# Attention applied in 64-key halves of the TensorE array, with parts of the unit reordered

### What does this kernel compute?

```python
dsx = x.reshape(B, C, gh, GS, gw, GS).max(axis=(3, 5))          # one pooled vector for each window
sim = jnp.einsum('icd,jed->icje', dsx, dsx)                     # then two top_k: sim_score, sim_index
w = jax.nn.softmax(sim_score, axis=-1)
context = jnp.einsum('nk,nkpc->npc', w, xw[sim_index])          # k = 3 neighbours, p = 64, c = 96
q = xw @ Wq + bq;  k = context @ Wk + bk;  v = context @ Wv + bv
attn = jax.nn.softmax(jnp.einsum('npc,nqc->npq', q, k) * scale, axis=-1)
out = jnp.einsum('npq,nqc->npc', attn, v) + lepe                # lepe: depthwise 3x3 conv in the window
out = out @ Wp + bp                                             # and x = x + out
```

### Which lines change?

The application of the weights was eight matmuls of 128 keys by 128 queries. Each took two windows at once, with a block-diagonal d_at whose other blocks were zero. It is now sixteen matmuls of 64 keys by 64 queries, alternately on the lower and the upper 64 partitions of the array. Each output half has a bank of its own in p_o. So d_at holds no zeros; it has half the size, and one ScalarE copy of 128 partitions fills it where two of 64 did. To put windows j and j + 8 side by side in the values, the table holds its 128 windows in another order (own in top_windows), and the scores read their context and write their column accordingly. On VectorE the addition of the output and its statistics now come ahead of the maximum, and the two additions of neighbours come after the subtraction and after the reciprocal. On ScalarE the weighing is written at the head of a step instead of at the end of the step before. On GpSimd the gathers are issued one piece later than before, two of them ahead of the division and one behind it.

```diff
--- before.py
+++ after.py
@@ -304,8 +304,10 @@
                     for u in range(2):
 
                         pool.wait_ge(sim, (i * 2 + u) * Q + 1)
-                        nc.gpsimd.tensor_copy(own[:, u, :], pooled[:, bass.ds((i * 2 + u) * 128, 128)]
-                                              ).then_inc(own_ready, 1)
+                        nc.gpsimd.tensor_copy(
+                            own[:, u, :].rearrange("c (r j h) -> c r h j", r=8, h=2),
+                            pooled[:, bass.ds((i * 2 + u) * 128, 128)].rearrange("c (r h j) -> c r h j", r=8, h=2)
+                        ).then_inc(own_ready, 1)
 
             @block.tensor
             def _(pe):
@@ -581,7 +583,7 @@
         ex = k.sb("d_ex", [128, 2, 8, P])
         vt = k.sb("d_vt", [128, 2, 8, C])
 
-        at = k.sb("d_at", [128, 2, UW, P])
+        at = k.sb("d_at", [128, 2, 8, P])
         mix = k.sb("d_mix", [128, C, P])
         near_in = k.sb("d_near", [128, RING, ROW])
         every = k.sb("d_every", [128, T, QUARTERS, TOPK], U32)
@@ -758,10 +760,10 @@
 
                     wait(pe, centred, n - 1)
                     for v in range(UW):
-                        half, col = v // 2 % 2, 2 * (v // 4) + v % 2
+                        half, col, context = v % 2, 2 * (v % 8 // 2) + v // 8, 2 * (v % 8) + v // 8
                         mm = nc.tensor.matmul(p_s[k % 2][half * P:(half + 1) * P, col, :],
                                               tq[:, k % 2, v * P:(v + 1) * P],
-                                              windows(k, v, v + 1, side)[:, 0, :], start=True, stop=True)
+                                              windows(k, context, context + 1, side)[:, 0, :], start=True, stop=True)
                     mm.then_inc(scores, 1)
 
                 def turn(n, k):
@@ -779,10 +781,11 @@
                     pe.wait_ge(values_out, n * 2 + 2)
                     wait(pe, added, n)
                     for j in range(UW // 2):
-
-                        mm = nc.tensor.matmul(
-                            p_o[:, 2 * j:2 * j + 2, :, :].rearrange("c n r k -> c (n r k)"), vt[:, k % 2, j, :],
-                            at[:, k % 2, 2 * j:2 * j + 2, :].rearrange("p n s -> p (n s)"), start=True, stop=True)
+                        for half in range(2):
+                            keys = slice(half * P, (half + 1) * P)
+                            mm = nc.tensor.matmul(p_o[:, half * 8 + j, :, :].rearrange("c r k -> c (r k)"),
+                                                  vt[keys, k % 2, j, :], at[keys, k % 2, j, :],
+                                                  start=True, stop=True)
                     mm.then_inc(attended, 1)
 
                 def step(n, k, i, side, live):
@@ -846,12 +849,14 @@
                 act.wait_ge(spread, 1)
                 for e in range(TURNS):
                     keep(0, e, 0)
-                weigh(1, 0)
                 act.wait_ge(ones, 1)
                 set_current(0, 0)
 
                 def step(n, k, i, side, live):
                     more = list(turns(k, i))
+                    t, h = mixed(k, i)
+                    if t is not None and within(t):
+                        weigh(t, h)
                     if live(n + 2):
                         current = (side + (k + 2) // BODY) % 2
                         if (k + 2) % BODY == 0:
@@ -869,21 +874,14 @@
                             keep(i + 1, more[1], 1 - side)
                     if live(n):
                         act.wait_ge(turned, n + 1)
-                        for h in range(2):
-
-                            ins = nc.scalar.copy(at[h * P:(h + 1) * P, k % 2, h::2, :],
-                                                 p_a[h * P:(h + 1) * P, :, :].rearrange("p i (n s) -> p (i n) s", n=2))
-                        ins.then_inc(turned_out, 1)
+                        nc.scalar.copy(at[:, k % 2, :, :], p_a[:].rearrange("p i (n s) -> p (i n) s", n=2)
+                                       ).then_inc(turned_out, 1)
                     for e in more[2:]:
                         keep(i + 1, e, 1 - side)
                     if live(n + 1):
                         act.wait_ge(centred, n + 2)
                         e = ex[:, (k + 1) % 2, :, :]
                         nc.scalar.activation(e, e, ACT.Exp, scale=SCALE).then_inc(exped, 1)
-                    t, h = mixed((k + 1) % BODY, i + (k + 1) // BODY)
-                    if t is not None and within(t):
-                        weigh(t, h)
-
                     if k == 1 and (not isinstance(n, int) or 0 <= n < N - BODY):
                         set_current(i + 1, 1 - side)
 
@@ -891,7 +889,6 @@
 
             @block.vector
             def _(dve):
-                nc.vector.memset(at[:], 0.0)
                 nc.vector.memset(cx[C:C + 1, :, :, :], 1.0).then_inc(ones, 1)
                 for h in range(QUARTERS):
                     ins = nc.vector.tensor_scalar(every[:, :, h, :], nbr_i[:], float(QUARTERS), float(h),
@@ -923,15 +920,6 @@
                     m, s = n + 1, (k + 1) % 2
                     t, h = mixed(k, i)
                     mixes = t is not None and within(t)
-                    if mixes:
-                        add_near(t, h, 1)
-                    if live(m):
-                        dve.wait_ge(scores, m + 1)
-                        nc.vector.tensor_reduce(mx[:, s, :], p_s[s][:], AX.X, ALU.max).then_inc(maxed, 1)
-                        dve.wait_ge(maxed, m + 1)
-                        nc.vector.tensor_tensor(ex[:, s, :, :], p_s[s][:],
-                                                mx[:, s, :].unsqueeze(2).to_broadcast([128, 8, P]),
-                                                ALU.subtract).then_inc(centred, 1)
                     if live(n - 2):
                         o, q = n - 2, k - 2
                         half = q % UPR
@@ -947,13 +935,22 @@
                                 stats[:, o * 12 + e * 6:o * 12 + e * 6 + 6]
                             ins = nc.vector.bn_stats(st, rows[:, e * 4:e * 4 + 4, half * 128:half * 128 + 128])
                         ins.then_inc(x1_ready, 1)
+                    if live(m):
+                        dve.wait_ge(scores, m + 1)
+                        nc.vector.tensor_reduce(mx[:, s, :], p_s[s][:], AX.X, ALU.max).then_inc(maxed, 1)
+                        dve.wait_ge(maxed, m + 1)
+                        nc.vector.tensor_tensor(ex[:, s, :, :], p_s[s][:],
+                                                mx[:, s, :].unsqueeze(2).to_broadcast([128, 8, P]),
+                                                ALU.subtract).then_inc(centred, 1)
                     if mixes:
-                        add_near(t, h, 2)
+                        add_near(t, h, 1)
                     if live(m):
                         dve.wait_ge(exped, m + 1)
                         nc.vector.tensor_reduce(sm[:, s, :], ex[:, s, :, :], AX.X, ALU.add).then_inc(softmaxed, 1)
                         dve.wait_ge(softmaxed, m * 2 + 1)
                         nc.vector.reciprocal(rs[:, s, :], sm[:, s, :]).then_inc(softmaxed, 1)
+                    if mixes:
+                        add_near(t, h, 2)
 
                 units(step)(dve)
 
@@ -990,24 +987,22 @@
                 pool.wait_ge(every_set, 1)
                 for p in range(QUARTERS * TOPK):
                     gather(0, p // TOPK, p % TOPK)
-                for p in range(RING + 1):
+                for p in range(RING):
                     gather_ahead(1, p)
 
                 def step(n, k, i, side, live):
                     m, s = n + 1, (k + 1) % 2
                     t, h = mixed(k, i)
                     if t is not None:
-                        gather_ahead(t, h * TOPK + 5)
-                        gather_ahead(t, h * TOPK + 6)
+                        gather_ahead(t, h * TOPK + RING)
+                        gather_ahead(t, h * TOPK + RING + 1)
                     if live(m):
                         pool.wait_ge(softmaxed, m * 2 + 2)
                         nc.gpsimd.tensor_tensor(ex[:, s, :, :], ex[:, s, :, :],
                                                 rs[:, s, :].unsqueeze(2).to_broadcast([128, 8, P]),
                                                 ALU.mult).then_inc(p_ready, 1)
-                    if t is not None and h < QUARTERS - 1:
-                        gather_ahead(t, h * TOPK + 7)
-                    if k == FIRST + 3:
-                        gather_ahead(i + 2, RING)
+                    if t is not None:
+                        gather_ahead(t, h * TOPK + RING + 2)
 
                 units(step)(pool)
 
```

### What did one profiled run look like?

How to read it: one execution, slowest core, us unless ns; L and a number is a source line. 1 busy time by engine, 2 the same in 40 slices (tenths; PEclk the granted TensorE clock), 3 DMA queues, 4 the chain that set the end, 5 groups by cost and what they waited for, 6 DMA issues and landing times. The chain is left out here.

```text
span 11148.8 us, 140331 instructions
## 1 busy us (share of the span) xinstructions
PE 9684.3 (87%) x43298; PEld 5120.9 (46%) x43298; DVE 6961.8 (62%) x7455; ACT 5900.0 (53%) x7562; POOL 3274.9 (29%) x1956
## 2 busy tenths in 40 slices
PE   7266888886898898988999899979998999899999
PEld 2024666654777777776333344423332333333333
DVE  9995334343666666666333222269998999755555
ACT  7324454443555555555233222269897777655555
POOL 0000000000323333332000000057776777644444
PEclk8677878787999999999999999999999999999999
DMA  6604566665777777785999666644545777799999
GB/s 169 172 25 108 160 184 173 166 188 165 241 233 248 242 245 247 236 257 171 311 337 336 218 204 204 200 143 174 179 171 210 267 260 266 227 291 272 273 272 265
DMA packets 988690, 2427.22 MB, mean 218 GB/s; under 512 B 456050, under 2 KB 655762, under 8 KB 828690
## 3 DMA queue, kind: packets, MB, share of 16 engines
q1 hardware_dynamic: 523538, 1920.00, 55.5%
q0 software_dynamic: 69632, 402.69, 10.7%
q10 hardware_dynamic: 395264, 100.67, 4.1%
HBM read 1516.36 MB, written 906.76 MB: 217 GB/s over the span
## 5 line engine op out<-in xcount | busy, mean ns | idle before, releaser
L1576 POOL TENSOR_TENSOR s_db<-s_dl,s_ui 128x1024 f32<-128x1024 f32 x384 | 909.3, 2368 | 2089.6 <-DVE s_dl L1614 2089.6
L1570 POOL TENSOR_TENSOR s_acc<-s_yt,s_acc 128x1024 f32<-128x1024 f32 x384 | 908.0, 2365 | 504.8 <-DVE s_yt L1609 256.1
L1292 PE MATMUL v_pc<-v_xi,v_band 128*128 128x512 f32 x2304 | 993.4, 594 | 46.9 <-DVE v_band L1252 25.9
L1603 DVE TENSOR_TENSOR_SCAN s_hs<-s_da,s_hs,s_p_b 128x1024 f32<-128x1024 f32 x384 | 901.0, 2346 | 40.3 <-DVE s_p_b L1599 0.5
L1784 POOL TENSOR_TENSOR o_gt<-o_tn,o_zi 96x1024 f32<-96x1024 f32 x256 | 602.2, 2352 | 863.8 <-DVE o_tn L1767 862.2
L1464 PE MATMUL s_p_c<-s_xd,s_pick 128*128 128x512 f32 x1536 | 754.3, 614 | 16.4
L1464 PE MATMUL s_p_d<-s_xd,s_wdt 128*128 128x512 f32 x1536 | 737.0, 602 | 7.5 <-DVE s_dl L1614 5.8
L783 PE MATMUL d_p_o<-d_at,d_vt 128*96 128x128 f32 x4096 | 567.9, 299 | 188.5 <-DVE d_pr L943 173.7
L1292 PEld LDWEIGHTS v_pc<-v_xi,v_band 128*128 128x128 f32 x2304 | 436.9, 190 | 603.4 <-issue 603.4
L1765 DVE TENSOR_TENSOR o_tn<-o_p_y,o_rs 96x1024 f32<-96x1024 f32 x256 | 312.5, 1221 | 605.4 <-ACT o_rs L1741 605.4
L1144 DVE TENSOR_SCALAR p_xo<-p_px,p_bcur 96x1024 f32<-96x1024 f32 x256 | 327.7, 1280 | 577.1 <-PE p_pz L1114 566.8
(11 more groups left out here) (175 smaller groups left out, 20092.8 us busy)
## 6 DMA issues: line engine op xcount, KB each, us to landing
s_ui<-mid_u SPq DMA_DIRECT2D x384, 512.0 KB, 4.3
a_x<-in_x SPq DMA_DIRECT2D x128, 768.0 KB, 5.2
l_xr<-in_x SPq DMA_DIRECT2D x128, 768.0 KB, 7.4
mid_xg<-l_xn ACTq DMA_DIRECT2D x128, 768.0 KB, 7.3
mid_part<-l_xr POOLq DMA_DIRECT2D x128, 768.0 KB, 6.9
d_pr<-mid_part SPq DMA_DIRECT2D x128, 768.0 KB, 5.3
d_xw<-in_x SPq DMA_DIRECT2D x128, 768.0 KB, 5.4
mid_x<-d_pr SPq DMA_DIRECT2D x128, 768.0 KB, 7.6
```

The lines of the kernel that those rows point to most:

```text
L1292: mm = nc.tensor.matmul(pc[j % 2 * GROUPS + g][:], band[:, j % 2, dx, :], xi[:, j % SLOTS, t, b:b + 2, dx:dx + W], start=(dx == 0), stop=( ...
L1570: nc.gpsimd.tensor_tensor(to, yt[:, g, :], to, ALU.add).then_inc(added, 1)
L1576: nc.gpsimd.tensor_tensor(db[:, m, :], dl[:, m, :], ui[:, ss, gg, :], ALU.mult).then_inc(gained, 1)
L1603: nc.vector.tensor_tensor_scan(hs[:, m % 4, r], da[:, m % 2, r], p_b[:, r], hs[:, (m + 1) % 4, last:last + 1], ALU.mult, ALU.add).then_inc ...
```

### How long did it take before?

| | us |
|---|---|
| median of 3 runs (lowest, highest) | 11141.65 (11132.41, 11169.88) |
| profiled execution: own time, span | 11150.48, 11148.8 |
| TensorE busy | 9684.3 |
| VectorE busy | 6961.8 |
| ScalarE busy | 5900.0 |
| GpSimd busy | 3274.9 |

### Did it help?

The kernel now needs 1.0% more time.

| | before | after |
|---|---|---|
| median, us (lowest, highest) | 11141.42 (11132.41, 11169.88) | 11258.4 (11248.96, 11265.35) |
| last application of weights begins at, us | 5279.1 | 5410.7 |
| TensorE busy, us | 9684.3 | 9889.3 |
| mean granted clock of TensorE, whole execution | 0.917 | 0.889 |

The changed kernel is slower by 1.0%: ratio 1.0102, 95% interval 1.0089 to 1.0115. The stage of attend ends about 131 us later, and the other stages give 20 us or so of that back. TensorE is busy 205 us longer, while its idle time falls by about 94 us (the span grew by 111.4). So the loss does not lie in waiting. Nor does it lie in the application itself, which is busy for less time (567.9 us before, 478.7 after).

The account below looks back on a forecast made before the run. Crossing units were taken as bound by TensorE, mixed units as held up by late neighbour pieces with all DMA engines busy. Savings of 40 + 90 = 130 us gave 11,010 us, range 10,890 to 11,180 us.

Parts of the forecast that it names:

- 40 us from the application: Crossing units: applying the weights in halves saves 0.3 us each, over 128 units about 40 us.
- 90 us from the order: Mixed units: about half of TensorE's 175 us wait for the residual addition goes, as the addition comes earlier; 90 us.
- A granted clock of 0.69 in a mixed unit: Mixed units before: quoted beside TensorE working 8.22 of 14.00 us, as neighbour pieces arrive late.
- The rival named for the slower side: Application: 32 weight loads one after another take 3.2 us instead of 1.91; about 11,215 us in all; slower had chance 0.15.
- Halves side by side: Application of weights: both key halves load and multiply together, 16 pairs at about 0.1 us, 1.6 us instead of 1.91.
- the 0.3 us forecast: Crossing unit: time saved by applying the weights in 1.6 us instead of 1.91.
- the waits for gathered pieces would remain: Mixed units: DMA waits of mixing, 113.2 and 82.0 us in 1,900 us, are kept in part.

### Why was the prediction wrong?

The prediction was 11,010 us (10,890 to 11,180), faster; measured were 11258.4 us against 11141.42, slower by 1.0%.

**The main cause is TensorE's clock.** A unit is 16 windows, and eight units make a body: four crossing units, in which TensorE turns the next table of contexts, and four mixed ones, in which that table is gathered and mixed and in which TensorE has gaps of up to 7 us. With the weights applied by 64-row matmuls, nearly every stretch at 1.2 GHz lasts 31 to 41 us, the gap included, though TensorE works all the time behind the gap (10.00 of 10.00 us busy at a granted clock of 0.50). With 128-row matmuls all but one are under 21 us. The stage of attention has 1,071 us at the low level instead of 416 us. Work done in 655 us at half the clock would take half of that at full clock, so 328 us is the most that this can cost; some of it lies in gaps. What it cost shows in the matmuls that the change left as they were: together they are busy 289 us longer (the queries alone 632.0 us instead of 524.8), and the application itself 89 us less.

Two runs show that the application in halves does this, and not the new order of weighing, additions and gathers: the order alone took 11023.48 us, with 394 us at the low level, and the halves alone 11443.61 us, with 1,442 us (these sums, and those below, run to 5,600 us, and the changed kernel then has 1,099 us); the kernel before took 11138.74 us beside them. So the halves cost 305 us without the new order and 235 us with it. Two more show that the rows count: six matmuls of 128 rows added to each mixed unit made the changed kernel faster (11205.9 us, 463 us at the low level), the same six on 64 rows of the array made it slower (11502.89 us, 1,095 us).

The Trainium skill, TensorE: Matmul & The Clock Gate, section "What's actually happening", says that the gate is set by how busy the engine has been of late. The trace agrees for the fall, which follows idle time (4.85 us of it ahead of the stretch shown for the changed kernel). For the return the measurement differs: TensorE, busy for 15.25 of 15.30 and then 10.00 of 10.00 us, stayed at 0.50 while its applications ran on 64 rows, and with the halves alone it did so for 108.93 of 111.00 us. Here the measurement decides. What it is about the 64-row matmuls that holds the clock down stays open.

**The step that failed: every term was priced at the full clock.** The sum, 40 us from the application and 90 us from the order, took durations at 2.4 GHz and left the clock as it was. A granted clock of 0.69 in a mixed unit was quoted, but only as a sign of waiting. What brings the clock back in those units was not asked; in the trace of the kernel before it returned during the 128-row application (2.95 us instead of 1.91), the very matmul that the change replaced. So the saving of 40 us put on the application in halves came out as a loss of 235 us, with the new order in both kernels. The rival named for the slower side, weight loads of the two halves running one after the other (11,215 us), came near in its time, but by luck: it is not what happened, since the 32 instructions took 1.57 us at the full clock and not 3.2.

**Halves side by side: right, but over-sized for the unit.** 32 instructions were put at 1.6 us and took 1.57 us at the full clock, against 1.91 before. The crossing unit gained less than the 0.3 us forecast. Two successive units, kernel after:

```profile
4350.21 1.57 PE L786 MATMUL d_p_o<-d_at,d_vt 64*96 64x64 f32 x32
4351.71 1.96 PE L731 MATMUL d_p_t<-d_xw,d_gcur 96*97 96x512 f32 x4
4353.51 1.03 PE L751 MATMUL d_p_v<-w_wvp,d_cx 96*128 96x96 f32 x8
...
4357.84 1.04 PE L742 MATMUL d_p_t<-w_ident,d_mix 128*96 128x128 f32 x8
4358.81 1.57 PE L786 MATMUL d_p_o<-d_at,d_vt 64*96 64x64 f32 x32
```

and the kernel before:

```profile
4236.32 1.04 PE L740 MATMUL d_p_t<-w_ident,d_mix 128*96 128x128 f32 x8
4237.20 1.91 PE L783 MATMUL d_p_o<-d_at,d_vt 128*96 128x128 f32 x16
4238.94 1.88 PE L729 MATMUL d_p_t<-d_xw,d_gcur 96*97 96x512 f32 x4
4240.66 1.03 PE L749 MATMUL d_p_v<-w_wvp,d_cx 96*128 96x96 f32 x8
...
4245.92 1.91 PE L783 MATMUL d_p_o<-d_at,d_vt 128*96 128x128 f32 x16
```

From one application to the next it is 8.60 us after and 8.72 us before. From the application's start to the queries' start 1.50 us stand against 1.74, a gain of 0.24; but the step into it grew from 0.88 to 0.97 us and the queries behind it from 1.72 to 1.80 us, which gives 0.17 us back. The remaining 0.05 us come from the scores. So the term of 40 us was worth 0.12 x 128, about 15 us, at the full clock. The Trainium skill, TensorEngine Tiling (Array Packing), section "Key Properties", says that a change of tiling mode drains the engine. The 0.09 us at the entry and the 0.08 us at the exit fit that; no run isolates it.

**The order: right, and under-sized.** The residual addition ahead of the maximum was to free TensorE of most of its wait, at about 90 us in the sum. The wait fell from 173.7 us in the whole execution to 1.5 us (to 13.4 us with the order alone), and the order alone saved 115 us. Part of the wait moved: TensorE waits 112.4 us for the copy of the values, where it was 22.7 us. That the waits for gathered pieces would remain was right too: 195.2 us before and 214.0 us after in the same 1,900 us, moved from VectorE to ScalarE.

### What carries over to other kernels?

Splitting a matmul over the halves of the array shortens it at a given clock, but where TensorE has gaps, first find in the trace which instruction brings the granted clock back, and measure before you take it away. Here it was the 128-row application behind the gaps. Price such a change with the low level in the sum, from the windows of granted clock. In this kernel the order without the halves is the better kernel, at 11023.48 us.

### What did the runs show of the hardware that was not expected?

- Added TensorE work made a kernel faster: 12 instructions on 128 rows more in each of 127 mixed units took the time of the changed kernel from 11258.4 to 11205.9 us, since the granted clock returned sooner (463 us at the low level instead of 1,099). The same 12 on 64 rows took it to 11502.89 us.
- Weight loads and matmuls of two 64-row halves appear to run side by side in float32: 32 instructions of 96 weight columns and 64 moving columns took 1.57 us, 0.049 us each. The same work on 128 rows, 16 instructions of 96 weight columns and 128 moving columns, took 1.91 us, 0.12 us each.
- In all kernels TensorE pauses once in two bodies, once in a turn of its loop, in front of the queries, with no releaser in the profile. Between 3,300 and 5,200 us these pauses sum to 54.8 us before, 44.0 with the order alone (both with 43,298 matmuls in the execution), 63.5 with the halves alone and 79.6 in the changed kernel (both 47,394), and 129.6 and 128.4 in the two with added work (48,918). They are longer where the loop has more instructions, but differ at equal counts too, and no run isolated the cause. They do not explain the low clock: with the 128-row work added they are the longest, and the clock returned soonest among the kernels with halves.
- What it is about 64 rows that keeps the clock low is not settled further than this: in the changed kernel the queries (96 rows) and values (96 rows), 5.3 us of them in a row, did not bring it back in most bodies but did in two, and the turn of four 128-row transposes in each unit did not by itself. With the halves alone the last body ran 111 us at 0.50, with queries, values, scores and such turns in it.
